# A graph-attention kernel: one gathered visit of 62 goes from GpSimd's indirect DMA to 128 row DMAs issued by SyncE

### What is the reference?

```python
def layer(h_in, p):
    Wl, asl, adl, Wel, ael, bl, gl, bel = p
    h = h_in @ Wl
    a = (h @ asl)[src_f] + (h @ adl)[dst_f] + ea_f @ (Wel @ ael)
    a = jnp.where(a > 0, a, 0.2 * a)
    m = jax.ops.segment_max(a, dst_f, num_segments=n)
    ea = jnp.exp(a - m[dst_f])
    denom = jax.ops.segment_sum(ea, dst_f, num_segments=n)
    alpha = ea / denom[dst_f]
    out = jax.ops.segment_sum(h[src_f] * alpha[:, None], dst_f, num_segments=n) + bl
    mu = jnp.mean(out, axis=-1, keepdims=True)
    var = jnp.var(out, axis=-1, keepdims=True)
    out = (out - mu) * jax.lax.rsqrt(var + 1e-05) * gl + bel
    return (out, None)
h, _ = jax.lax.scan(layer, x, (W, att_src, att_dst, W_e, att_edge, bias, ln_gamma, ln_beta))
```

### What was edited?

- Pool gathers 61 visits of a superblock instead of 62. Only the first two superblocks of the first layer keep 62.
- The source numbers of the last visit are kept in DRAM (`vsrc`) and loaded by SP into one partition (`spix`). SP reads them into registers, eight at a time, and issues one DMA of 520 bytes for each of the 128 rows.
- SP starts these when the second half of the slots is free; DVE waits for the 61 gathers and for the 128 rows.
- The loads of edge features and the stores of their products in the first layer are issued by ACT instead of SP.
- On SP, the stores of the masks at the start of the kernel no longer stand between edge-feature transfers.

```diff
                 @block.sync
                 def _(sp):
...
+                    fetch = [sp.alloc_register(f"row{k}") for k in range(16)]
+
+                    def load_sources(order, m_sb, h):
+                        sp.wait_ge(s["spix_loaded"], 16 * order + 1)
+                        sp.sem_inc(s["sp_paused"], 1)
+                        sp.dma_start(spix[:, h, :], vsrc[bass.ds(m_sb * G + G - 1, 1), :]).then_inc(s["spix_loaded"], 16)
+
+                    def fetch_rows(g, order, h):
+
+                        sp.wait_ge(s["slots_free"], 2 * g + 2)
+                        sp.sem_inc(s["sp_paused"], 1)
+                        sp.wait_ge(s["spix_loaded"], 16 * order + 17)
+                        sp.sem_inc(s["sp_paused"], 1)
+                        for r0 in range(0, P, 8):
+                            some = fetch[r0 % 16:r0 % 16 + 8]
+                            sp.load(some, spix[0:1, h, r0:r0 + 8])
+                            for k in range(8):
+                                row = sp.snap(some[k], min_val=0, max_val=N - 1)
+                                sp.dma_start(ring[r0 + k:r0 + k + 1, h * G + G - 1, 0:ROW], table[bass.ds(row, 1), :])\
+                                    .then_inc(rows_fetched[h][k % 2], 16)
...
+                    def superblock(l, pr, h):
+                        m_sb = 2 * pr + h
+                        order = l * NSB + m_sb
+                        if isinstance(l, int):
+                            store_ti(m_sb, h)
+                        sp.wait_ge(s["struct_used"], l * NSB + m_sb + 1)
+                        load_rows(m_sb + 2, h, not isinstance(l, int))
+                        load_sources(order, m_sb + 2, h)
+                        for q in range(2):
+                            next_rd(l, m_sb + 1, m_sb + 2, q)
+                        fetch_rows(l * NSB + m_sb + 2, order, h)
...
                     with sp.Fori(1, L) as l:
                         store_table(l)
+                        for h in range(2):
+                            load_sources(l * NSB - 2 + h, h, h)
+                        sp.wait_ge(s["table_stored"], 16 * NQ * (l + 1))
+                        fetch_rows(l * NSB, l * NSB - 2, 0)
                         for q in range(2):
                             next_rd(l, 0, 1, q)
+                        fetch_rows(l * NSB + 1, l * NSB - 1, 1)
...
                 @block.gpsimd
-                    def superblock(l, pr, h, fresh_wait):
+                    def superblock(l, pr, h, fresh_wait, slots=G - 1):
...
-                        for k in range(G):
+                        for k in range(slots):
...
                 @block.scalar
                     def item(j, jpar, half, nxt, before):
...
+                        load_ea(jpar, nxt)
+                        if not rest:
+                            store_t(j - 1, 1 - jpar, before)
                         keep_t(c, jpar, 0, half, p)
...
                                     else:
+                                        load_ea(jp, j - EXTRA + 1)
+                                        store_t(j - 1, 1 - jp, j - EXTRA - 2)
                                         keep_t(c - 1, jp, 0, half)
...
                 @block.vector
-                        dve.wait_ge(gathered[h], 16 * G * pair)
+                        dve.wait_ge(gathered[h], 16 * ((G - 1) * pair + 1))
+                        for i in range(2):
+                            dve.wait_ge(rows_fetched[h][i], 8 * P * (pair - 1) + 1)
```

More of the change, by code:

```diff
@@ L86, in build @@
     rdrows = nc.dram_tensor("rdrows", (NVB, P), BF16).ap()
+    vsrc = nc.dram_tensor("vsrc", (NVB, P), INT32).ap()
     tirows = nc.dram_tensor("tirows", (NV, L * P), FP32).ap()
@@ L163, in build @@
             cvs = sb("cvs", [G, 2], INT32)
+            spix = sb("spix", [1, 2, P], INT32)
             rdall = sb("rdall", [P, 2, HG * P], BF16)
@@ L217, in build @@
                      "var_made", "std_made", "std_turned", "nodes_cleared", "x_beta", "centred", "v_made",
-                     "v_stats", "v_spread", "v_var", "v_std", "v_std_turned", "v_scales", "out_made", "out_stored", "x_again", "base_set",
+                     "v_stats", "v_spread", "v_var", "v_std", "v_std_turned", "v_scales", "out_made", "out_stored", "x_again", "base_set", "spix_loaded",
                      "ea_turned", "ea_kept", "t_made", "t_kept", "t_masked",
                      "chunk_staged", "d_taken", "fcol_made", "outside_made", "act_paused",
-                     "pool_paused", "pe_paused", "dve_paused"]
+                     "pool_paused", "pe_paused", "dve_paused", "sp_paused"]
             s = {n: sem("l_" + n) for n in names}
@@ L227, in build @@
             gathered = [sem("l_gathered0"), sem("l_gathered1")]
+            rows_fetched = [[sem(f"l_rows_fetched{h}{i}") for i in range(2)] for h in range(2)]
             ea_loaded = [sem("l_ea_loaded0"), sem("l_ea_loaded1")]
@@ L346, in store_masks @@
                             .then_inc(z["masks_stored"], 16)
+                        sp.dma_start(vsrc[b0 * P:b1 * P, :].rearrange("(b r) e -> r b e", r=P),
+                                     eit[:, b0:b1, P + 2:EIW]).then_inc(z["masks_stored"], 16)
                     for h in range(2):
                         sp.sem_inc(ti_stored[h], 1)
+                        for i in range(2):
+                            sp.sem_inc(rows_fetched[h][i], 1)
+                    sp.sem_inc(s["spix_loaded"], 1)
                     sp.dma_start(cl, chunk_last.partition_broadcast(P)).then_inc(z["dst_loaded"], 16)
@@ L359, in _ @@
                                  params.partition_broadcast(P)).then_inc(z["weights_loaded"], 16)
-                    load_ea(0, 0, PRE[0][1])
-                    load_ea(1, 1, PRE[1][1])
                     store_table(0)
@@ L367, in _ @@
                     sp.dma_start(ntile[:, :], packed).then_inc(z["row_back"], 16)
[L368 to L389, removed]
@@ new lines, in _ @@
+                    store_masks(0)
+                    store_masks(1)
+                    sp.wait_ge(z["ends_made"], 1)
+                    for f in range(2):
+                        sp.dma_start(perv[f, :].rearrange("(b r) -> b r", r=P), pv2[:, f, :])\
+                            .then_inc(z["ends_stored"], 16)
+                    sp.wait_ge(z["ends_stored"], 32)
+                    sp.wait_ge(z["masks_stored"], 96)
+                    load_rows(0, 0, False)
+                    load_rows(1, 1, False)
@@ L390, in _ @@
+                    load_rd(0, 0, 0, None)
+                    sp.wait_ge(s["rd_spread"], 16)
+                    load_rd(1, 0, 1, None)
                     for q in range(2):
                         next_rd(0, 0, 1, q)
-                    with sp.Fori(0, EPAIRS) as pr:
-                        for h in range(2):
[L394 to L415, removed]
+                    def superblock(l, pr, h):
[9 more added lines that the diff above has]
+                        fetch_rows(l * NSB + m_sb + 2, order, h)
@@ L417, in _ @@
+                    with sp.Fori(0, NP2 - 1) as pr:
+                        for h in range(2):
+                            superblock(0, pr, h)
                     for h in range(2):
@@ L429, in _ @@
                         store_table(l)
+                        for h in range(2):
+                            load_sources(l * NSB - 2 + h, h, h)
+                        sp.wait_ge(s["table_stored"], 16 * NQ * (l + 1))
+                        fetch_rows(l * NSB, l * NSB - 2, 0)
                         for q in range(2):
                             next_rd(l, 0, 1, q)
+                        fetch_rows(l * NSB + 1, l * NSB - 1, 1)
                         with sp.Fori(0, NP2 - 1) as pr:
                             for h in range(2):
[L434 to L437, removed]
+                                superblock(l, pr, h)
                         for h in range(2):
@@ L456, in _ @@
                     sp.wait_ge(s["out_stored"], 16 * (-(-full // 4) + 1))
+                    sp.wait_ge(s["spix_loaded"], 16 * (L * NSB - 2) + 1)
                     sp.wait_ge(s["rd_spread"], 16 * (L * RLAYER + 2))
@@ L517, in _ @@
                     layer_start(0)
-                    with pool.Fori(0, EPAIRS + 1) as pr:
+                    for h in range(2):
+                        items = (h + 1) * (EPS_ // 2)
+                        superblock(0, 0, h, [items + (EXTRA + 2) // 2, items + (EXTRA + 1) // 2], G)
+                    with pool.Fori(1, EPAIRS + 1) as pr:
                         for h in range(2):
@@ L790, in keep_t, with load_ea, store_t, item @@
                             .then_inc(s["t_kept"], 1)
-                    def item(j, jpar, half):
+                    def load_ea(par, tile):
+                        dst, src = ea_source(par, tile)
+                        act.dma_start(dst, src).then_inc(ea_loaded[par], 16)
+                    def store_t(j, par, tile):
+                        act.wait_ge(s["t_kept"], 2 * j + 2)
```

(21 more changed lines are left out.)

### What does the profiler show before the change?

One profiled execution on the slowest core, in us unless ns is written; L12 is line 12 of the kernel. 1 busy time (PEld: TensorE's weight loads), 2 busy tenths in 40 slices (PEclk: granted clock), 3 DMA queues, 4 the chain that ended last, 5 costly groups with the idle time before them and its releaser, 6 DMA issues. The chain is left out here.

```text
span 6547.5 us, 140015 instructions
## 1 busy us (share of the span) xinstructions
PE 4170.0 (64%) x20672; PEld 3568.3 (54%) x20673; DVE 3563.3 (54%) x13752; ACT 1925.1 (29%) x6098; POOL 4650.5 (71%) x4897
## 2 busy tenths in 40 slices
PE   7788888878887545555555555644555555655562
PEld 7777777777786334444444444433444444444442
DVE  4455555555556645555555555554555555555557
ACT  2344343334333222222222222222222222322223
POOL 6677777777777277777777777727777777777771
PEclk6666566666655655555555555565555555555555
DMA  7444444444443223333333333322333333333331
GB/s 202 131 136 133 132 136 132 137 139 133 133 132 88 59 74 82 81 81 86 82 81 81 81 86 81 81 58 74 81 81 81 87 81 82 81 81 87 81 81 54
DMA packets 288240, 636.98 MB, mean 97 GB/s; under 512 B 119645, under 2 KB 161137, under 8 KB 287809
## 3 DMA queue, kind: packets, MB, share of 16 engines
q0 software_dynamic: 160368, 326.43, 21.7%
q1 hardware_dynamic: 122685, 301.15, 13.7%
q10 hardware_dynamic: 4756, 5.61, 0.3%
HBM read 609.97 MB, written 22.83 MB: 97 GB/s over the span
## 5 line engine op out<-in xcount | busy, mean ns | idle before, releaser
L477 POOL DMA_INDIRECT ring<-table,ixs x4836 | 4588.0, 949 | 1727.2 <-issue 1693.8
L671 PE MATMUL bank<-ring,hot 128*128 x9672 | 2640.0, 442 | 709.3 <-DVE hot L1146 441.1
L671 PEld LDWEIGHTS bank<-ring,hot 128*128 128x128 f32 x9672 | 2164.4, 314 | 937.9 <-issue 925.8
L1141 DVE TENSOR_TENSOR nodes<-nodes,bank 128x134 f32 x4836 | 1423.1, 294 | 1395.0 <-PE bank L671 986.6
L1146 DVE TENSOR_SCALAR hot<-iota_row,rdcol 128x128 f32<-128x128 f32 x4836 | 1368.1, 302 | 276.3 <-issue 231.0
L857 ACT ACTIVATE ring<-ring,wcol x4836 | 1457.0, 389 | 136.9 <-DVE ring L1115 131.8
L846 ACT ACTIVATE wrow<-diff 62x128 f32<-62x128 f32 x78 | 24.1, 309 | 3369.4 <-DVE diff L1103 3369.4
L616 PE MATMUL bank<-dsplit,hot_t 128*128 x4836 | 684.7, 183 | 335.1 <-issue 92.4
L616 PEld LDWEIGHTS bank<-dsplit,hot_t 128*128 128x128 bf16 x4836 | 533.1, 118 | 609.9 <-issue 532.4
L552 PEld LDWEIGHTS bank<-vcol,eat 128*128 128x128 f32 (+1 forms) x3136 | 594.8, 282 | 1.1 <-issue 0.7
L552 PE MATMUL bank<-vcol,eat 128*128 128x3 f32 (+1 forms) x3136 | 560.2, 301 | 0.4 <-ACT tcol L789 0.3
(11 more groups left out here) (184 smaller groups left out, 1411.0 us busy)
## 6 DMA issues: line engine op xcount, KB each, us to landing
rdall<-rdrows SPq DMA_DIRECT2D x158, 992.0 KB
ea<-in_edge_attr SPq DMA_DIRECT2D x197, 512.0 KB
ring<-table,ixs POOLq DMA_INDIRECT x4836
table<-hbuf SPq DMA_DIRECT2D x36, 260.0 KB, 3.0
strow<-struct SPq DMA_DIRECT2D x80, 77.5 KB
tirow<-tirows SPq DMA_DIRECT2D x54, 93.0 KB
tnat<-tcol SPq DMA_DIRECT2D x195, 12.0 KB
out<-nodes SPq DMA_DIRECT2D x12, 256.0 KB
```

The source lines that it names most:

```text
L477: p.indirect_dma_start(ring[:, h * G + k, 0:ROW], None, table, bass.IndirectOffsetOnAxis(ixs[:, h, k:k + 1], 0))\
L671: t.matmul(visit_sum(u), hot[:, u % 8, :], ring[:, bass.ds(h * G + q * HG + u, 1), :], start=True, stop=True)\
L1141: v.tensor_tensor(own, own, visit_sum(u), ALU.add)\
```

### What were the times without the change?

| | us |
|---|---|
| median of 3 runs (lowest, highest) | 6541.8 (6539.86, 6545.01) |
| profiled execution, time | 6549.25 |
| profiled execution, span | 6547.5 |
| POOL busy | 4650.5 (71%) |
| PE busy | 4170.0 (64%) |
| DVE busy | 3563.3 (54%) |
| ACT busy | 1925.1 (29%) |

### Faster or slower?

The edit cost 3.0% of the run time.

The changed kernel took 6741.09 us (median of 4 runs, 6728.29 to 6759.3) beside 6542.29 us for the kernel before (median of 4 runs beside it, 6539.86 to 6545.01). The ratio is 1.0304, with a 95% interval of 1.0291 to 1.0317: about 199 us slower.

What follows compares the result with a forecast made beforehand. Pool's gathers were taken to bound the inner layers, with SP keeping up. Gains of 65 us there and 5 us in the first layer, less 5 us for ACT, made 65 us: 6476 us, range 6440 to 6590 us.

Steps and rivals of the forecast that it cites:

- Pool paces the inner layers: Inner layers: 62 gathers on Pool take 77.5 us, the whole period of a superblock.
- a gather is worth 1.25 us for each superblock: Inner layers: one gather less shortens each of 52 superblock periods by 1.25 us, 65 us in all.
- The wait for gathers: Inner layers: DVE waited 489.0 us for gathers in 49 waits, some 10 us for each superblock.
- SP keeps up: SP, each superblock: about 62 us for rows and register loads plus some 4 us stay under Pool's 76.3 us.
- 62 us for the rows: SP, each superblock: 55 us for 128 row DMAs and 7 us for 16 register loads.
- 4 us for its other work: SP, each superblock: everything besides the rows and their register loads takes some 4 us.
- the 0.43 us that I put for want of a row: SP: cost assumed for each of 16 register loads, 7 us in all, since no profile row shows one.
- the pace of the issues themselves: SP: register-addressed issues start 0.43 us apart, so 128 rows take 55 us.
- the rows have some 85 us: SP's fetch begins about 9 us ahead of the end of its successor's gathers, leaving some 85 us.
- The way to the other side: SP at 0.6 us a row needs 88 us and becomes the bound, near 7300 us; chance of slower 0.25.
- the first layer gains nothing: First layer: period about 79 us either way, almost no gain; four superblocks without edge work may give 5 us.
- ACT's transfers lose 5 us: First layer: transfers on ACT add perhaps 1 us to each item of about 9 us, 5 us lost.

### Why was the prediction wrong?

The main cause of the 199 us is SP's program. With the change SP needs 80.5 us of its own for every superblock of the inner layers, 67 of them for 128 row DMAs and their register loads, while Pool's 61 gathers need 76.3 us; SP became the slowest engine, and DVE waited 745.4 us for its rows. With the wait between the two halves of `rdall` (7.0 us per superblock) taken out of SP's program and the DMAs left as they were, the kernel took 6530.19 us instead of 6741.09; with 15 of the 16 register loads taken out (12.7 us), 6505.51 us. The kernel before took 6548.02 us beside these two.

- That Pool paces the inner layers and that a gather is worth 1.25 us for each superblock: right. With the 15 register loads out SP kept up, and the inner layers became 29.2 and 29.0 us shorter, of 32.5 forecast for each. The wait for gathers, put at some 10 us for each superblock, was read too long, which changes nothing in the sum: the 489.0 us hold 49.1 and 48.6 us at the starts of the inner layers, and in the second layer from 2400 to 4200 us a wait was 7.8 us (171.9 us in 22 waits).
- That SP keeps up, with 62 us for the rows and 4 us for its other work: this is the step that failed. The two together took 80.5 us and not 66. The rows took 67, because a load of eight registers cost 0.85 us and not the 0.43 us that I put for want of a row; the pace of the issues themselves, 0.43 us forecast, was 0.42. The larger miss was the 4 us: the other work took 13.5 us. I counted the issues of SP's old duties and not the waits in them that don't depend on the computing engines. SP issues the second half of `rdall` (the two 992 KB loads of each superblock) only when the first has landed, 7.0 us. In the second layer before the change that wait was hidden behind the longer wait for DVE's `hot_t`, 1306.4 us in 47 waits in a stretch of 1800 us; once SP had no time to spare, it stood in the open. From the end of the rows to the next `strow` another 3.0 us passed where SP's loop turns back, and 0.3 us in the middle of a pair (3190.66 to 3190.97). The wait for the first half could have been read: SP's waits of the kernel before, over the whole span, have it four times, where it was the one that ended last.

```profile
SPq L325 <- DMA rdall<-rdrows: 13.7, 3, 4.7
SPq L326 <- DMA rdall<-rdrows: 7.8, 1, 7.8
```

- That the rows have some 85 us, since the fetch begins 9 us ahead of the end of the gathers: true for a single superblock (with the register loads out, rows issued from 2492.15 on were used at 2582.3, 90 us later) and of no use. What counts is the sum of SP's work over a superblock, as it repeats. 80.5 us each time use up any lead.
- The way to the other side was named, SP as the bound, but with the wrong trigger, a row cost of 0.6 us. Rows at 0.42 us were enough, with the dearer register loads and the wait beside them, and SP took 80.5 us where that rival had 88.
- That the first layer gains nothing and ACT's transfers lose 5 us: with the row DMAs left out and ACT's transfers and the moved stores of the masks kept, the kernel took 6541.58 us, ratio 0.999 (0.998 to 1.0001), so they cost nothing. In the first layer nothing was gained: with the register loads out it ended 15.0 us later than before, with the wait between the halves out 28.8 us later (2250.97 us), and with the change as it stood 65.9 us later.

The Trainium skill, in "Runtime: NRT & Kernel Launch", section "Instruction fetch mechanics", puts a bulk register load from HBM at about 200 ns per register. Here eight registers from SBUF took 0.85 us, 106 ns each, about half of that; every load was of eight registers, so no run shows whether the cost grows with their number. The same section says that a taken branch outside the window of fetched instructions stalls the engine. The 3.0 us at the turn of SP's loop, against 0.3 us in the middle of the pair of superblocks, agree with it in kind, though no run here took the branch away.

What stays open: why the first layer did not come out level in the two kernels in which SP kept up in the inner layers (the wait between the halves out, or 15 register loads out). So 15.0 to 28.8 us of the 65.9 us that the change lost there aren't shown to be SP's program. The clock granted to PE from 300 to 2100 us, 0.61 there against 0.66 with the row DMAs left out, goes the same way, but the kernel before had 0.61 too and ended that layer earlier. No run separated the two, and each layer was read from one profiled execution.

### What carries over to other kernels?

An engine that only issues transfers has a busy time too, though the profile counts none: add up, for one period, its issues, its register loads and those of its waits that end with its own DMAs, and compare the sum with the period of the bound. A wait that never shows because a longer one hides it can come back when the engine is filled, as these 7.0 us did; look for it in the few places where nothing hides it. The work moved must leave the new owner below the old one's new period, here 76.3 us, and not merely within the time from the first moment it may start to the moment its result is needed.

### What did the runs show that was not expected?

- A load of eight registers by SP from SBUF took 0.85 us (781 ns by its own record), as much as two of the row DMAs at 0.42 us each.
- The rows came quickly: DVE went on 2.2 us after the last of 128 DMAs of 520 bytes was issued, and Pool's gathers kept their 950 ns beside them.
- Removing a wait moved a part of it: with the wait between the halves of `rdall` out, SP's load of the source numbers, issued just ahead of them, cost 2.8 us of waiting in each superblock, where the changed kernel showed none in that stretch. It left SP at 76.5 us for a superblock, no faster than Pool.
